# A graph network on one core: one-hot packs with the six chunks innermost, and the first layer's products split by TensorE and ScalarE

### What does this kernel compute?

```python
# 1: two complex layers; every node has 66 neighbours, found by sorting the list by (node, neighbour)
nbrs = nbr[lexsort((nbr, nodes))].reshape(N, deg)
h = crelu(h @ W.T + b); out = w[0] * h + sum(w[1 + k] * h[nbrs[:, k]] for k in range(deg))
# 2: GCN with degree norm
agg = segment_sum((dis[row] * dis[col])[:, None] * (x @ W.T + b)[row], col)
# 3: segment_max of h[src] - h[dst], then a feed-forward block (ffn1, gelu, ffn2)
# 4: edge weights
out = segment_sum((x @ W)[col] * norm[:, None], row)
```

### Which lines change?

The one-hot packs are laid out with the chunk as the innermost index (step one), where it was the middle one; the iota is held six times in bf16 (`each_value`, 128x128x6) in place of `iota_bf` broadcast over the chunks, and the compared entries are broadcast over the middle index instead of the innermost. TensorE so reads the weights and the moving columns of a build with a step of six elements: 12 bytes in bf16, 24 bytes in the weighted packs' float32. GpSimd's split goes: each pair job becomes three, in which TensorE forms the same float32 products again and subtracts the parts already taken by a product with a negated bf16 identity, and ScalarE copies each result to bf16. The feed-forward weights are loaded later, and their memory serves as the fifth pack until then.

```diff
-        iota_bf = sb("iota_bf", [P, P], BF16)
+        each_value = sb("each_value", [P, P, PACK], BF16)
+        neg_ident = sb("neg_ident", [P, P], BF16)
...
-            return (memory[:, 0:PL].rearrange("p (c f) -> p c f", c=PACK),
-                    memory[:, PL:PL + PC].rearrange("p (c f) -> p c f", c=PACK))
+            return (memory[:, 0:PL].rearrange("p (f c) -> p f c", c=PACK),
+                    memory[:, PL:PL + PC].rearrange("p (f c) -> p f c", c=PACK))
...
-        packs1 += [pack(pack_extra[:, :])]
+        packs1 += [pack(w_ffn[:, :].bitcast(BF16))]
...
-            return (m[:, a:a + WLOW].rearrange("p (c f) -> p c f", c=PACK),
-                    m[:, a + WLOW:a + WLOW + WCODE].rearrange("p (c f) -> p c f", c=PACK),
-                    m[:, a + WLOW + WCODE:a + WLOW + WCODE + WCODE // 2].bitcast(BF16).rearrange("p (c f) -> p c f", c=PACK))
+            return (m[:, a:a + WLOW].rearrange("p (f c) -> p f c", c=PACK),
+                    m[:, a + WLOW:a + WLOW + WCODE].rearrange("p (f c) -> p f c", c=PACK),
+                    m[:, a + WLOW + WCODE:a + WLOW + WCODE + WCODE // 2].bitcast(BF16).rearrange("p (f c) -> p f c", c=PACK))
...
-        ajobs += [("pair", j) for j in range(-(-T // 2))]
+        pair_parts = [(k - part, part) for k in range(PAIR_JOBS + 2) for part in range(3) if 0 <= k - part < PAIR_JOBS]
+        ajobs += [("pair", j, part) for j, part in pair_parts]
...
-            sp.wait_ge(split_done, -(-T // 2))
...
+            sp.wait_ge(built_taken, 2 * RG * RS)
+            sp.dma_start(w_ffn1, ffn1_w).then_inc(loaded["ffn"], 16)
+            sp.dma_start(w_ffn2, ffn2_w.rearrange("(c p) f -> p c f", p=P)).then_inc(loaded["ffn"], 16)
...
-            pool.tensor_copy(iota_bf[:, :], iota_f[:, :]).then_inc(consts_ready, 1)
-
-
-            done = [0]
-
-            def split(ins):
-
-                done[0] += 1
-                ins.then_inc(split_step, 1)
-                pool.wait_ge(split_step, done[0])
-
-            for j in range(-(-T // 2)):
-                a, b = 2 * j, min(2 * j + 2, T)
-                whole = stage_pair[:, a:b, :]
-                high, mid, low = (part[:, a:b, :] for part in split_pair)
-                pool.wait_ge(a_taken, AJ["pair", j] + 1)
-                split(pool.tensor_copy(high, whole))
-                split(pool.tensor_tensor(whole, whole, high, ALU.subtract))
-                split(pool.tensor_copy(mid, whole))
-                pool.tensor_tensor(low, whole, mid, ALU.subtract).then_inc(split_done, 1)
...
+            pe.wait_ge(neg_ready, 1)
+            for j, part in pair_parts:
+                b = a_bank(("pair", j, part))
+                if part:
+                    pe.wait_ge(a_taken, AJ["pair", j, part - 1] + 1)
                 for t in range(2 * j, min(2 * j + 2, T)):
                     o = b[:, (t % 2) * 256:(t % 2) * 256 + 256]
                     pe.matmul(o, cols_of(T2, t), coef[0][:, 0:2, :].rearrange("p a f -> p (a f)"), start=True, stop=False)
                     mm = pe.matmul(o, cols_of(T3, t), coef[0][:, 2:4, :].rearrange("p a f -> p (a f)"),
-                                   start=False, stop=True)
+                                   start=False, stop=part == 0)
+                    for above in range(part):
+                        mm = pe.matmul(o, neg_ident[:, :], split_pair[above][:, t, :], start=False, stop=above == part - 1)
...
-                    mm = pe.matmul(bank[4 + i % CBANKS][:, c * CT:(c + 1) * CT], packs[i % OH][0][0:CE, c, :],
-                                   packs[i % OH][1][0:CE, c, :], start=True, stop=True)
+                    mm = pe.matmul(bank[4 + i % CBANKS][:, c * CT:(c + 1) * CT], packs[i % OH][0][0:CE, :, c],
+                                   packs[i % OH][1][0:CE, :, c], start=True, stop=True)
...
-                    mm = pe.matmul(bank[4 + n % CBANKS][:, c * CT:(c + 1) * CT], low[0:CE, c, :], code[0:CE, c, :],
+                    mm = pe.matmul(bank[4 + n % CBANKS][:, c * CT:(c + 1) * CT], low[0:CE, :, c], code[0:CE, :, c],
...
+            act.activation(neg_ident[:, :], ident[:, :], ACT.Copy, scale=-1.0).then_inc(neg_ready, 1)
...
-            for j in range(-(-T // 2)):
-                n = 2 if 2 * j + 1 < T else 1
-                take(("pair", j), stage_pair[:, 2 * j:2 * j + n, :].rearrange("p t f -> p (t f)"), width=256 * n)
+            for j, part in pair_parts:
+                a, b = 2 * j, min(2 * j + 2, T)
+                take(("pair", j, part), split_pair[part][:, a:b, :].rearrange("p t f -> p (t f)"), width=256 * (b - a))
...
-            each_low = iota_bf[0:CE, :].rearrange("p (o c) -> p o c", o=1).to_broadcast((CE, PACK, P))
-            each_code = iota_bf[0:CE, 0:CT].rearrange("p (o c) -> p o c", o=1).to_broadcast((CE, PACK, CT))
+            each_low, each_code = each_value[0:CE, :, :], each_value[0:CE, 0:CT, :]
 
             def one_hots(turned_pair, packs, n, u):
                 own = bass.ds(n * PACK, PACK)
                 for v, each, out_ap, width in ((turned_pair[0], each_low, packs[u][0], P),
                                                (turned_pair[1], each_code, packs[u][1], CT)):
-                    v = v[0:CE, own].rearrange("p (c o) -> p c o", o=1).to_broadcast((CE, PACK, width))
+                    v = v[0:CE, own].rearrange("p (o c) -> p o c", o=1).to_broadcast((CE, width, PACK))
                     dve.tensor_tensor(out_ap[0:CE, :, :], v, each, ALU.is_equal).then_inc(pack_ready[u], 1)
 
             for u in range(OH):
...
-                    return row[0:CE, own].rearrange("p (c o) -> p c o", o=1).to_broadcast((CE, PACK, width))
+                    return row[0:CE, own].rearrange("p (o c) -> p o c", o=1).to_broadcast((CE, width, PACK))
```

More of the change, by code:

```diff
@@ L85 @@
 NVEC = 23
+PAIR_JOBS = -(-T // 2)
 WP = 12
@@ L159, in gnn_kernel @@
         w_upd = sb("w_upd", [P, 2, P])
-        w_ffn1 = sb("w_ffn1", [P, FFN])
-        w_ffn2 = sb("w_ffn2", [P, FFN // P, P])
+        w_ffn = sb("w_ffn", [P, 2 * FFN])
+        w_ffn1 = w_ffn[:, 0:FFN]
+        w_ffn2 = w_ffn[:, FFN:2 * FFN].rearrange("p (c f) -> p c f", c=FFN // P)
         wt_all = sb("wt_all", [P, 5, P])
@@ L208, in gnn_kernel @@
                       for i in range(2)]
-        stage_pair = shared[:, 0:2 * NP].rearrange("p (t f) -> p t f", f=2 * P)
         split_pair = [flat(r).bitcast(BF16).rearrange("p (t f) -> p t f", f=2 * P) for r in (R1, R2, R3)]
@@ L243, in gnn_kernel @@
         PL, PC = PACK * P, PACK * CT
-        pack_extra = sb("pack_extra", [P, PL + PC], BF16)
         def pack(memory):
-            return (memory[:, 0:PL].rearrange("p (c f) -> p c f", c=PACK),
-                    memory[:, PL:PL + PC].rearrange("p (c f) -> p c f", c=PACK))
+            return (memory[:, 0:PL].rearrange("p (f c) -> p f c", c=PACK),
+                    memory[:, PL:PL + PC].rearrange("p (f c) -> p f c", c=PACK))
         packs0 = [pack(oh_memory[:, u * (PL + PC):(u + 1) * (PL + PC)]) for u in range(OH)]
         packs1 = [pack(m.bitcast(BF16)) for m in (flat(coef[0]), flat(coef[1]), flat(wt_all), flat(looked_up))]
-        packs1 += [pack(pack_extra[:, :])]
+        packs1 += [pack(w_ffn[:, :].bitcast(BF16))]
         turned0 = (low_turned, code_turned)
@@ L314, in grows @@
             return buf[:, 4 * g:4 * g + GW[g] // P, :]
-        loaded = {k: sem(f"loaded_{k}") for k in ("edges", "x", "weights", "vectors", "t")}
+        loaded = {k: sem(f"loaded_{k}") for k in ("edges", "x", "weights", "vectors", "t", "ffn")}
         x_zeroed = sem("x_zeroed")
@@ L334, in gnn_kernel @@
         wsum_landed, carry_ready = sem("wsum_landed"), sem("carry_ready")
-        split_step, split_done = sem("split_step"), sem("split_done")
+        neg_ready = sem("neg_ready")
         chunks_loaded, codes_ready = sem("chunks_loaded"), sem("codes_ready")
@@ L398, in _ @@
             sp.dma_start(w_upd[:, :, :], W_upd.rearrange("(a p) f -> p a f", p=P)).then_inc(loaded["weights"], 16)
-            sp.dma_start(w_ffn1[:, :], ffn1_w).then_inc(loaded["weights"], 16)
-            sp.dma_start(w_ffn2[:, :, :], ffn2_w.rearrange("(c p) f -> p c f", p=P)).then_inc(loaded["weights"], 16)
             for k, v in (("b1r", b1r), ("b1i", b1i), ("eb1r", eb1r), ("eb1i", eb1i), ("b2r", b2r), ("b2i", b2i),
@@ L564, in _ @@
             pool.wait_ge(const_step, 10)
-            pool.tensor_copy(iota_bf[:, :], iota_f[:, :]).then_inc(consts_ready, 1)
-            done = [0]
-            def split(ins):
-                done[0] += 1
-                ins.then_inc(split_step, 1)
-                pool.wait_ge(split_step, done[0])
-            for j in range(-(-T // 2)):
-                a, b = 2 * j, min(2 * j + 2, T)
-                whole = stage_pair[:, a:b, :]
-                high, mid, low = (part[:, a:b, :] for part in split_pair)
-                pool.wait_ge(a_taken, AJ["pair", j] + 1)
-                split(pool.tensor_copy(high, whole))
-                split(pool.tensor_tensor(whole, whole, high, ALU.subtract))
```

(16 more changed lines are left out.)

### What did one profiled run look like?

How to read it: one execution, slowest core, us unless ns; L and a number is a source line. 1 busy time by engine, 2 the same in 40 slices (tenths; PEclk the granted TensorE clock), 3 DMA queues, 4 the chain that set the end, 5 groups by cost and what they waited for, 6 DMA issues and landing times.

```text
span 3417.5 us, 39425 instructions
## 1 busy us (share of the span) xinstructions
PE 2131.6 (62%) x13469; PEld 1645.9 (48%) x13469; DVE 2778.4 (81%) x4173; ACT 638.3 (19%) x1150; POOL 1266.2 (37%) x1094
## 2 busy tenths in 40 slices
PE   4000699999957626333333333333585999999996
PEld 3000355555523314323222322222355999999996
DVE  8999999324999954888887888897438899989998
ACT  2000333200034401111111111111121222223221
POOL 4200300230009923777777777777540000003000
PEclk8555699997989965555555555555685999989998
DMA  1000121141400002555555555555400000001000
GB/s 47 0 0 13 60 102 68 44 167 46 170 7 14 0 19 72 150 155 148 150 151 152 149 147 150 148 147 153 98 25 0 1 1 1 1 1 40 1 1 20
DMA packets 158386, 240.99 MB, mean 71 GB/s; under 512 B 68579, under 2 KB 85621, under 8 KB 155822
## 3 DMA queue, kind: packets, MB, share of 16 engines
q10 hardware_dynamic: 59328, 108.03, 9.9%
q0 software_dynamic: 32832, 60.12, 7.6%
q1 hardware_dynamic: 66093, 71.03, 6.2%
HBM read 154.90 MB, written 84.17 MB: 70 GB/s over the span
## 4 chain that ended last, share of the span: by engine, by line
PE 38%; POOL 25%; DVE 21%; issue 12%; DMA 3%; ACT 0%; DVEq 0%; POOLq 0%; SPq 0%; ACTq 0%
POOL shared L607 19%; PE bank L1017 13%; PE bank L1024 8%; PE bank L769 6%; POOL T L634 6%; DVE sort_memory L1396 3%; DVE sort_memory L1397 3%; PE bank L772 3%; DMA shared<-table,idx 2%; PE bank L690 1%; PE bank L692 1%; PE bank L745 1%; DMA idx<-m_dram 1%; DVE sort_memory L1383 1%; DVE sort_memory L1371 1%
## 5 line engine op out<-in xcount | busy, mean ns | idle before, releaser
L607 POOL DMA_INDIRECT shared<-table,idx x816 | 823.5, 1009 | 350.2 <-issue 242.0
L852 PE MATMUL bank<-ident,shared 128*128 128x128 f32 x816 | 227.5, 434 | 679.4 <-DMA shared<-table,idx 679.4
L634 POOL DMA_INDIRECT T<-row_scan,last_row x50 | 221.6, 4433 | 876.4 <-DMA row_scan<-T 861.8
L1017 PEld LDWEIGHTS bank<-R 99*128 99x128 f32 x4200 | 543.0, 201 | 6.0 <-issue 3.3
L1017 PE MATMUL bank<-R 99*128 99x75 f32 x4200 | 533.3, 281 | 5.2 <-DVE R L1794 3.1
L852 PEld LDWEIGHTS bank<-ident,shared 128*128 128x128 f32 x816 | 146.1, 217 | 760.6 <-DMA shared<-table,idx 756.3
L1575 DVE TENSOR_TENSOR_SCAN shared<-shared,bank 128x512 f32<-128x512 f32 x204 | 261.1, 1280 | 185.5 <-PE bank L852 125.9
L1024 PE MATMUL bank<-shared,R 128*128 128x216 f32 (+1 forms) x1500 | 338.6, 356 | 0.0
L1791 DVE TENSOR_TENSOR R<-sort_memory,iota_bf 99x768 f32<-99x768 bf16 x350 | 334.1, 954 | 0.0
L1180 ACT ACTIVATE shared<-bank 128x512 f32<-128x512 f32 x204 | 121.8, 597 | 962.5 <-PE bank L860 953.5
L1256 ACT ACTIVATE shared<-bank 128x450 f32<-128x450 f32 x350 | 197.2, 563 | 550.3 <-PE bank L1017 550.3
(11 more groups left out here) (344 smaller groups left out, 2837.7 us busy)
## 6 DMA issues: line engine op xcount, KB each, us to landing
shared<-restart_max ACTq DMA_DIRECT2D x208, 256.0 KB, 3.7
scan<-shared ACTq DMA_DIRECT2D x204, 256.0 KB, 3.4
shared<-count_dram SPq DMA_DIRECT2D x10, 2812.5 KB, 9.9
count_dram<-shared SPq DMA_DIRECT2D x7, 2812.5 KB, 8.2
shared<-table,idx POOLq DMA_INDIRECT x816, 3.3
idx<-m_dram SPq DMA_DIRECT2D x204, 2.0 KB
T<-keep_rows SPq DMA_DIRECT2D x2, 1575.0 KB, 6.7
row_scan<-T SPq DMA_DIRECT2D x12, 256.0 KB, 3.1
```

The lines of the kernel that those rows point to most:

```text
L607: pool.indirect_dma_start(rows[:, s, j, :], None, table_dram, bass.IndirectOffsetOnAxis(ap=idx[s][:, j:j + 1], axis=0))\
L634: pool.indirect_dma_start(whole_rows[:, t, :], None, row_scan, bass.IndirectOffsetOnAxis(ap=last_row[:, t:t + 1], axis=0))\
L852: mm = pe.transpose(bank[s][:, j:512:4], rows[:, s, j, :], ident[:, :])
L1017: mm = pe.matmul(bank[4 + n % CBANKS][:, c * CT:(c + 1) * CT], low[0:CE, c, :], code[0:CE, c, :], start=True, stop=True)
```

### How long did it take before?

| what | value |
|---|---|
| median of 3 | 3417.42 us |
| the profiled execution: time, span | 3419.35 us, 3417.5 us |
| busy PE, PEld, DVE, ACT, POOL | 62%, 48%, 81%, 19%, 37% |
| chain: weighted builds (L1017), weighted sums (L1024) | 13.3%, 8.0% |
| chain: whole-row gathers (L634) | 5.5%, one of them 167.11 us long, from 1029.94 us |
| GpSimd's split (L581 to L584), four lines | 12.6 + 17.7 + 10.9 + 17.5 us |

### Did it help?

The edit cost 15.6% of the run time.

The changed kernel takes 3953.61 us (median of 4; 3944.07 to 3968.18), the kernel before 3417.43 us in the same comparison: ratio 1.1558, 95% interval 1.1499 to 1.1617. It is 16% slower, where about 3% faster was forecast.

The account below looks back on a forecast made before the run. VectorE was taken to bound the sort and the packs built again (TensorE after the change), TensorE the first layer's loop and last weighted stage. Gains of 30 + 12 + 55 = 97 us, perhaps a few more, gave 3318 us, range 3262 to 3405.

Parts of the forecast that it names:

- The last network's weighted packs: Last weighted stage: TensorE busy 334 of 335 us against 311 for VectorE, so the new layout gives nothing.
- The other way: TensorE pays for stepped reads: weighted builds' 454 us grow by a third, 16-bit builds too; about 3500 us; slower: 0.17.
- The first layer's loop: First layer's packs: TensorE busy for all 227 us, so only about 12 us come, in the 25 packs ahead.
- The packs built again: Loop rebuilding 117 packs: VectorE falls to 0.90 us a pack, TensorE then bounds; 49 us, some 55 with packs just before.
- the forecast had a few: GpSimd's blocked gathers may start earlier, for a few us more beyond the sum.
- The sort: Sort: moving the split off GpSimd frees 17 us in one line of half-exchanges, 30 us in all.
- the mechanism for VectorE: One-hot packs: an operand that repeated one value now advances by one element, so VectorE takes 0.90 us for 1218 elements.

### Why was the prediction wrong?

The main cause of the measured outcome: in the last network TensorE reads its float32 one-hot weights with a step of 24 bytes, and at the full clock that doubles every pass of the weighted builds, from 107 to 217 ns. The stage grew from 769.0 to 1348.8 us, by 580 us, while the rest of the kernel gained 38, which makes the 542 us between the two traces. With only the weighted packs laid out as before, the kernel took 3389.88 us, ratio 0.9873 to the kernel before; with only the weights stepped it took 3907.94 us and with only the columns stepped 3469.55 us, so nearly all of it is the weights: the stage took 781.6 us with neither stepped, 853.3 with the columns alone and 1360.5 with the weights alone.

Point by point:

- **The last network's weighted packs "give nothing", because TensorE bounds that stage (334 of 335 us busy).** This step failed: the stage was put at no change and took 580 us more. The bound was named rightly, and it was just what made the change dangerous: the layout that helps VectorE, which had slack there, is paid by the reads of TensorE, which had none. The sum took TensorE's work as unchanged, as its operations, shapes and counts are. The layout also brought VectorE little there: two of its three operations on a weighted pack write float32 and took 952 ns against 954 and 622 against 624.
- **The other way, that TensorE pays for reading with a step, was named and under-priced.** It was to grow the weighted builds' 454 us by a third, for about 3500 us in all, with a chance of 0.17. The size came from a comparison of two weight loads, 217 and 230 ns, at half the clock. That row could not show the price: at half the clock a stepped pass takes 216 to 226 ns and a contiguous one 215, and only the full clock parts them, 217 against 107. The builds' busy time grew by 437 us, to nearly twice (533.3 to 970.3), where a third was allowed for, and the clock came on top.
- **The clock was left out.** The granted clock of the weighted stage fell from 0.95 to 0.67 with the stepped weights, and to 0.81 with a step of 12 bytes, but stayed at 0.97 when only the columns were stepped. What TensorE did in the stretches before it fell was passes at 217 ns in place of 107. At half the clock the sums between the builds take 1.52 us for four passes in place of 0.75, though their operands did not change. A pack takes 3.36 us in place of 2.07 at the full clock, which for 350 packs is 452 us of the 580, so about 128 us are left and go with the clock.
- **The first layer's loop would not change, but for 12 us in its first packs.** It grew by 46 us, from 258.6 to 304.9 us, 1.36 to 1.77 us a pack: there TensorE was the bound too, and the moving 16-bit columns with a step of 12 bytes cost about 68 ns a product. With the columns contiguous and the weights stepped a pack took 1.41 us, and with a step of two elements in all packs the stage took 248.4 us against 258.8 with all packs as before, close to the 12 us.
- **The packs built again would gain 55 us, as VectorE gets faster and TensorE then bounds at 0.98 us a pack.** Half of it came. VectorE's pair of one-hots went from 1.40 to 0.86 us (0.90 was forecast), yet the loop fell only by 27 us, from 262.5 to 235.6: VectorE waited another 0.34 us at each pack for TensorE, which so took 1.20 us, as its reads are stepped there too. With a step of two elements the loop took 186.9 us, 76 us less than before. The stage behind it, whose gathers had waited for VectorE, gave 26 us more (1413.2 to 1387.5), where the forecast had a few.
- **The sort would gain 30 us.** Right: the first build came 31.6 us earlier, the half-exchanges took 685 ns where they had taken 820 beside GpSimd's split, and with the split alone the kernel took 3399.61 us, 33.7 us less than the one before.

With a step of two elements in all packs, 8 bytes in float32, the kernel took 3316.67 us in its one run against 3433.32 us for the kernel before on the same chip, 117 us less, where 99 us were forecast for the change. So the mechanism for VectorE held; what the sum lacked was the price of the new step on TensorE. The four steps measured (107, 114, 167, 217 ns at 4, 8, 12, 24 bytes) fit the 16-byte lines of which the Trainium skill speaks ("SBUF — State Buffer", section "Door 1: The DMA port swizzle"), but no run kept the step and moved the data against such a line, so that this is the cause is not shown. Why the clock falls with stepped weights is open: no run held the reads and changed the clock.

### What carries over to other kernels?

A layout that gives one engine a unit step can give another a long one: before it is chosen, ask which engine bounds the stage and what its access pattern becomes, for weights and columns and for each type apart. A price read at half of TensorE's clock says nothing of the full clock, since a slow clock can hide slow reads: here 226 ns against 215 at half the clock, at the start of the stage, and 217 against 107 at the full one. A middle way, here two chunks innermost instead of six, can keep most of the fast side's gain (1.06 us a pack on VectorE, against 1.40 before and 0.86 with six) at almost no cost on the other (114 ns a pass against 107).

### What was not expected of the hardware?

- Stepped float32 weight reads take about the same time at both clocks: 217 ns a pass at the full clock, 216 at half.
- Stepping hits different sides by type: in float32 at 24 bytes the weights (107 to 213 ns a pass) far more than the columns (136); in 16 bits at 12 bytes the columns (37 to 103 ns a product, with both stepped) far more than the weights (8 ns a product).
- While VectorE ran its 16-bit one-hots back to back, one indirect transfer of GpSimd stood for 167.11 us in the kernel before, and the other gathers of that round came only after VectorE's loop, in this window (its length, then busy us and count of PE, PEld, DVE, ACT and POOL; 25 operations of GpSimd in 22.70 us):

```profile
1197.00:1237.00 40.00, 14.71 (x77) 7.21 (x75) 7.50 (x4) 1.35 (x3) 22.70 (x25) 0.74 0.15 41
```

In the changed kernel no gather took over 1.62 us and that round was done within the loop; VectorE has gaps of 0.34 us after each pack there. With a step of two elements one gather again stood for 111.61 us, with a step of three for 113.95, with only the weights stepped for 116.52, and with all packs as before for 165.63. Gaps of VectorE hardly explain it: with only the columns stepped it was busy for 146.18 us of the 150 from 1030 us on, and there no gather took over 1.74 us. The stage behind the loop took 1410 to 1421 us in the five kernels with such a gather and 1381 to 1388 us in the three without. What blocks GpSimd here stays open.
